# A six-layer local-attention stack on one core: sums of squares on eight array tiles, the value product in two halves of the sequence, and an order of work of its own

**Profiler page.** How to read it: one execution, slowest core, us unless ns; L and a number is a source line. 1 busy time by engine, 2 the same in 40 slices (tenths; PEclk the granted TensorE clock), 3 DMA queues, 4 the chain that set the end, 5 groups by cost and what they waited for, 6 DMA issues and landing times.

```text
span 2149.4 us, 81160 instructions
## 1 busy us (share of the span) xinstructions
PE 1888.2 (88%) x35624; PEld 963.4 (45%) x35624; DVE 1624.3 (76%) x2479; ACT 1401.2 (65%) x2514; POOL 1113.0 (52%) x317
## 2 busy tenths in 40 slices
PE   1386786788999999999998999999999999999986
PEld 0011121124556555455555555554555555555553
DVE  7365473727889888788887888788888788889873
ACT  0032324176878887688777787777877778778772
POOL 8000000017776575666657576665756566576540
PEclk9567676799999999999999999999999999999997
DMA  3321303000000000000000000000000000000001
GB/s 101 59 39 21 62 4 65 6 15 3 4 3 18 22 8 13 4 18 23 8 12 4 18 19 11 5 12 18 18 13 3 14 18 18 13 3 13 3 3 60
DMA packets 27768, 41.46 MB, mean 19 GB/s; under 512 B 2505, under 2 KB 24392, under 8 KB 26568
## 3 DMA queue, kind: packets, MB, share of 16 engines
q1 hardware_dynamic: 27400, 36.05, 7.1%
HBM read 30.61 MB, written 5.24 MB: 17 GB/s over the span
## 4 chain that ended last, share of the span: by engine, by line
PE 71%; issue 22%; POOL 3%; DVE 2%; ACT 2%; DMA 0%; POOLq 0%; ACTq 0%; DVEq 0%
PE Y L311 44%; PE X L311 27%; POOL big L1342 2%; POOL big L1359 1%; ACT big L852 1%; DVE big L1160 0%; ACT big L782 0%; DVE big L1169 0%; ACT big L837 0%; PE X L773 0%; DVE big L1128 0%; DMA scored_out<-rot_sb 0%; ACT big L885 0%; DVE big L1152 0%; DVE X L1133 0%
## 5 line engine op out<-in xcount | busy, mean ns | idle before, releaser
L1367 POOL TENSOR_TENSOR big<-big,rot_sb 128x2048 f32<-128x2048 f32 x96 | 438.7, 4570 | 550.8 <-ACT big L782 550.8
L311 PE MATMUL X<-big 32*64 32x64 f32 (+5 forms) x24984 | 547.3, 222 | 72.7 <-DMA big<-piece_scratch 34.9
L311 PEld LDWEIGHTS X<-big 32*64 32x64 f32 (+3 forms) x24984 | 397.2, 120 | 348.8 <-issue 222.6
L852 ACT ACTIVATE big<-big,negb,rn 128x64 f32<-128x64 f32 x1536 | 523.8, 431 | 4.2 <-DVE negb L1138 3.9
L1376 POOL TENSOR_TENSOR big<-big 128x2048 f32<-128x2048 f32 x96 | 435.3, 4560 | 0.3 <-DVE big L1169 0.3
L782 ACT ACTIVATE big<-Y 128x1024 f32<-128x1024 f32 (+1 forms) x336 | 298.9, 899 | 193.2 <-PE Y L311 159.7
L311 PE MATMUL Y<-xs,slab 128*128 128x512 f32 x768 | 392.9, 635 | 21.2 <-issue 17.2
L1160 DVE TENSOR_TENSOR big<-Y,rot_sb 128x1024 f32<-128x1024 f32 x192 | 234.1, 1219 | 38.4 <-ACT big L782 38.2
L1169 DVE STREAM_SHUFFLE big<-big 128x2048 f32<-128x2048 f32 x96 | 248.6, 2589 | 0.0
L1359 POOL TENSOR_TENSOR big<-big 128x512 f32<-128x512 f32 x16 | 20.3, 1268 | 404.6 <-DVE big L1100 404.6
L311 PE MATMUL Y<-slab,xs 128*32 128x128 f32 x6144 | 201.5, 275 | 29.8 <-issue 21.5
(11 more groups left out here) (108 smaller groups left out, 1898.2 us busy)
## 6 DMA issues: line engine op xcount, KB each, us to landing
slab<-qkv SPq DMA_DIRECT2D x12, 768.0 KB, 4.4
big<-piece_scratch SPq DMA_DIRECT2D x36, 128.0 KB
big<-piece_scratch SPq DMA_DIRECT2D x12, 384.0 KB
piece_scratch<-rot_sb SPq DMA_DIRECT2D x8, 384.0 KB, 2.5
w_sb<-w SPq DMA_DIRECT2D x6, 341.0 KB
wo_sb<-wo SPq DMA_DIRECT2D x12, 128.0 KB, 2.1
wo_sb<-wo SPq DMA_DIRECT2D x24, 64.0 KB, 2.3
big<-x SPq DMA_DIRECT2D x4, 256.0 KB, 3.8
```

The source lines that it names most:

```text
L311: return pe.matmul(o, l, r, start=start, stop=stop, **k)
L852: n = act.activation(seg, seg, ACT.Exp, bias=negb[:, p, w:w + 1], scale=rn[:, par, p, w:w + 1])
L1367: pool.tensor_tensor((uq, uk)[t].rearrange("p (b t) -> p b t", b=B), (qE, kE)[t].rearrange("p (b t) -> p b t", b=B), rot_sb[:, 2 * t + 1:2 ...
```

**Starting point.**

| | before |
|---|---|
| median of 3 timed runs | 2146.12 us (2144.62 to 2149.19) |
| the profiled execution: time / span | 2151.19 us / 2149.4 us |
| TensorE matmuls busy | 1888.2 us (88%), 35624 records |
| VectorE busy | 1624.3 us (76%) |
| ScalarE busy | 1401.2 us (65%) |
| GpSimd busy | 1113.0 us (52%) |
| chain that ended last, by engine | PE 71%, issue 22%, POOL 3%, DVE 2%, ACT 2% |

**Reference program.**

```python
for i in range(6):                                   # x: 4 batches x 512 x 128, float32
    x = attn_layer(shift_tokens(x), Wqkv[i], ...) + x
    x = ffn_layer(shift_tokens(x), ...) + x

def attn_layer(x, Wqkv, qs, ksc, Wo):                # 16 heads of 64
    q, k, v = split_heads(x @ Wqkv)
    q = q / norm(q) * qs ;  k = k / norm(k) * ksc    # the norms need sum(q*q), sum(k*k) per head and token
    q, k = rotary(q), rotary(k)
    sim = q @ k.T * 8                                # windows of 32 tokens: own and previous window
    out = softmax(masked sim) @ v
    return out @ Wo
```

**Modification.** Sums of squares: part 1 of q and k now goes to the partner quadrant (`hh ^ p`), and part 0 and part 1 have a bank each. Four places of the array (64 rows x 32 columns) become eight, each with two matmuls to accumulate instead of four; there are still 16. The read-out on VectorE grows from 128x512 to 128x1024, and its small operands lie in SBUF instead of PSUM. Scores of part 1 and V are laid out to fit, so the output weights load in one transfer instead of three.

Value product: one call covered one part and all 16 windows; now it covers both parts and 8 windows, and matmuls of the two parts alternate. Each call still has 64 matmuls, but they stand on eight places (32 rows x 64 columns) instead of four. Both evacuations now wait for the second call.

```diff
-        sumcols = ((512, 545, 544, 543), (513, 512, 545, 544))
+        sumcols = ((512, 545), (513, 512))
-        ss_t = sb("ss_t", [128, NW, 32])
+        ss_t = sb("ss_t", [128, 2, NW, 32])
+        ss_q, ss_r = mx0[:].rearrange("p h q -> p (h q)"), mneg[:].rearrange("p q h -> p (q h)")
...
+        def heads_v(par, pp, hh):
+            a = slab[:, par, pp, 2, 64 * hh:64 * hh + 64]
+            return bass.AP(a.tensor, a.offset, [list(a.ap[0]), [2 * 3 * 128 + 64 - 128 * hh, 2], [1, 64]])
...
-            def norms(i):
+            def norms(i, out):
                 ...
                 for t in range(2):
-                    for p in range(2):
-                        for pp in range(2):
-                            for hh in range(2):
-                                r, c = slice(64 * hh, 64 * hh + 64), sumcols[hh][2 * t + p]
-                                o = 1024 * p + 512 * pp
-                                n = mm(bank(Y, 1)[64 * pp + 32 * hh:64 * pp + 32 * hh + 32], const_sb[r, c:c + 32],
-                                       (sqq, sqk)[t][r, o:o + 512], start=t + p == 0, stop=t + p == 2)
+                    for pp in range(2):
+                        for hh in range(2):
+                            for p in range(2):
+                                r, c = slice(64 * hh, 64 * hh + 64), sumcols[hh][t]
+                                z, o = 64 * pp + 32 * (hh ^ p), 1024 * p + 512 * pp
+                                n = mm(out[z:z + 32, 512 * p:512 * p + 512], const_sb[r, c:c + 32],
+                                       (sqq, sqk)[t][r, o:o + 512], start=t == 0, stop=t == 1)
...
-            def outputs(i, par, p):
+            def outputs(i, par, half):
                 ...
-                for w in range(NW):
+                for w in range(8 * half, 8 * half + 8):
                     n = 2 * W if w < NW - 1 else W
                     for pp in range(2):
                         for hh in range(2):
-                            r, z = slice(64 * pp + 32 * hh, 64 * pp + 32 * hh + 32), 64 * (hh ^ p)
-                            c, o = 1024 * p + 64 * w + 32, 1024 * p + 512 * pp + W * w
-                            q = mm(X[z:z + 64, o:o + n], V[par][r, w, 64 * p:64 * p + 64], Pt[r, c:c + n],
-                                   start=w == 0, stop=w == NW - 1, skip_group_check=True)
-                q.then_inc(o_mm[p], 1)
+                            r = slice(64 * pp + 32 * hh, 64 * pp + 32 * hh + 32)
+                            for p in range(2):
+                                c, o, z = 1024 * p + 64 * w + 32, 1024 * p + 512 * pp + W * w, 64 * (hh ^ p)
+                                q = mm(X[z:z + 64, o:o + n], V[par][r, w, 64 * p:64 * p + 64], Pt[r, c:c + n],
+                                       start=w == 0, stop=w == NW - 1, skip_group_check=True)
+                q.then_inc(o_mm[half], 1)
...
-                v.transpose(ss_t[:].rearrange("p w c -> p (w c)"), bank(Y, 1)).then_inc(ss_tr, 1)
+                v.transpose(ss_t[:].rearrange("p h w c -> p (h w c)"), src).then_inc(ss_tr, 1)
```

More of the change, by code:

```diff
@@ L493, in scores @@
                 o.then_inc(s_mm[p], 1)
-            def outputs(i, par, p):
-                for k in range(3):
+            def outputs(i, par, half):
+                for k in ((2, 0), (1,))[half]:
                     need(pe, v_ev[k], i + 1)
-                need(pe, pt_ok[p], i + 1)
+                if half == 0:
+                    for p in range(2):
+                        need(pe, pt_ok[p], i + 1)
                 stand(pe)
-                for w in range(NW):
+                for w in range(8 * half, 8 * half + 8):
                     n = 2 * W if w < NW - 1 else W
@@ L557, in quarter @@
                 if Q.on(0):
[L558 to L565, removed]
+                    need(pe, q_cos[0], Q.item(0, 1) + 1)
+                    key(1, Q.batch(0), 0)
+                    need(pe, q_cos[1], Q.item(0, 1) + 1)
+                    key(1, Q.batch(0), 1)
+                if Q.on(-2):
+                    if Q.on(0):
+                        need(pe, nb_ok[1], Q.item(0, 0) + 1)
                     elif Q.on(-1):
                         need(pe, o_ev[1], Q.item(-1, 0) + 1)
[L568 to L573, removed]
+                    elif Q.on(-3):
+                        need(pe, h_ok[2], Q.part(-3) + 1)
+                    else:
+                        need(pe, o_ev[1], Q.item(-2, 1) + 1)
+                    if Q.on(0):
+                        need(pe, nb_ok[1], Q.item(0, 0) + 1)
+                    elif Q.on(-1):
+                        need(pe, o_ev[1], Q.item(-1, 0) + 1)
+                    elif Q.on(-3):
+                        need(pe, z_add, Q.part(-3) + 1)
+                    else:
+                        need(pe, o_ev[1], Q.item(-2, 1) + 1)
+                    spread(Q.part(-2), bank(X, 2, 2))
                 if Q.on(-1):
@@ L577, in quarter @@
                     elif Q.on(-2):
-                        need(pe, c_sq, Q.part(-2) + 1)
-                        need(pe, c_id, Q.part(-2) + 1)
+                        need(pe, vr, VSTEPS * Q.part(-2) + VSTEPS)
                     else:
@@ L585, in quarter @@
                         need(pe, o_ev[0], Q.item(-1, 0) + 1)
+                    if Q.on(-2):
+                        need(pe, t_ok, Q.part(-2) + 1)
+                    elif Q.on(0):
+                        need(pe, nb_ok[1], Q.item(0, 0) + 1)
+                    else:
+                        need(pe, o_ev[1], Q.item(-1, 0) + 1)
                     outputs(Q.item(-1, 1), 1, 0)
                 if Q.on(0):
-                    need(pe, k_cos[1], Q.item(0, 1) + 1)
-                    value(1, Q.batch(0), 1)
+                    need(pe, k_cos[0], Q.item(0, 1) + 1)
+                    norms(Q.item(0, 1), bank(Y, 0, 2))
+                if Q.on(-2):
+                    if Q.on(0):
+                        need(pe, k_cos[1], Q.item(0, 1) + 1)
+                    else:
+                        need(pe, c_sq, Q.part(-2) + 1)
+                        need(pe, c_id, Q.part(-2) + 1)
+                    if Q.on(0):
+                        need(pe, k_cos[1], Q.item(0, 1) + 1)
+                    elif Q.on(-1):
+                        need(pe, y_add, Q.item(-1, 0) + 1)
+                    elif Q.on(-3):
+                        need(pe, h_ok[0], Q.part(-3) + 1)
+                    else:
+                        need(pe, y_add, Q.item(-2, 0) + 1)
+                    hidden(Q.part(-2), 0, bank(Y, 2, 2), Q.depth(-2))
+                if Q.on(-1):
+                    outputs(Q.item(-1, 1), 1, 1)
+                if Q.on(0):
+                    need(pe, ss_tr, Q.item(0, 1) + 1)
+                    value(1, Q.batch(0), 2)
+                    need(pe, ss_tr, Q.item(0, 1) + 1)
+                    value(1, Q.batch(0), 0)
                 if Q.on(-2):
@@ L598, in quarter @@
                     elif Q.on(-3):
-                        need(pe, h_ok[0], Q.part(-3) + 1)
+                        need(pe, h_ok[1], Q.part(-3) + 1)
                     else:
                         need(pe, o_ev[0], Q.item(-2, 1) + 1)
[L602 to L633, removed]
+                    hidden(Q.part(-2), 1, bank(X, 0, 2))
                     if Q.on(-1):
@@ L637, in quarter @@
                         need(pe, t_ok, Q.part(-2) + 1)
[L638 to L644, removed]
+                    hidden(Q.part(-2), 2, bank(X, 2, 2))
                 if Q.on(0):
@@ L647, in quarter @@
                         need(pe, h_ok[0], Q.part(-2) + 1)
+                    else:
+                        need(pe, k_cos[1], Q.item(0, 1) + 1)
+                    value(1, Q.batch(0), 1)
+                if Q.on(1):
+                    if Q.on(0):
+                        need(pe, v_ev[2], Q.item(0, 1) + 1)
+                    if Q.on(0):
+                        need(pe, v_ev[0], Q.item(0, 1) + 1)
+                    query(0, Q.batch(1), 0, Q.part(1), Q.depth(1) if Q.batch(1) == 0 else None)
+                if Q.on(0):
+                    if Q.on(-2):
+                        need(pe, h_ok[2], Q.part(-2) + 1)
+                    elif Q.on(-1):
+                        need(pe, o_ev[1], Q.item(-1, 1) + 1)
+                    else:
+                        need(pe, nb_ok[1], Q.item(0, 0) + 1)
+                    masks(1)
+                if Q.on(-1):
+                    if Q.on(0):
+                        need(pe, v_ev[1], Q.item(0, 1) + 1)
+                    elif Q.on(-2):
+                        need(pe, h_ok[0], Q.part(-2) + 1)
+                    else:
+                        need(pe, v_ev[1], Q.item(-1, 1) + 1)
+                    out_project(Q.item(-1, 1), 1, bank(Y, 2), Q.depth(-1) if Q.batch(-1) == 0 else None)
+                if Q.on(0):
+                    scores(Q.item(0, 1), 1, 1)
+                    if Q.on(-2):
+                        need(pe, h_ok[1], Q.part(-2) + 1)
                     elif Q.on(-1):
@@ L653, in quarter @@
                 if Q.on(1):
```

(172 more changed lines are left out.)

196 lines of the change are left out of this document (40 added, 156 removed).

**Forecast.** The prediction took TensorE to set the pace, with little room on VectorE. From 2146 us it took off 82 (sums of squares) and 48 (value product) and added 38 (new stalls): 2054 us, range 2005 to 2120 us.

**After the run.** The kernel now needs 11.9% more time.

The changed kernel took 2400.52 us (median of 4 runs, 2390.74 to 2403.33) against 2145.61 us before (2144.62 to 2149.19): a ratio of 1.1185, 95% interval 1.1159 to 1.1211. It is 255 us slower.

The account below looks back on a forecast made before the run.

Parts of the forecast that it names:

- TensorE sets the pace before: In the 24 quarters TensorE sets the pace: 271.33 of 283 us busy at clock 0.99, VectorE 234.76 us.
- Sums of squares, 3.4 us a quarter, 82 us in all: Sums-of-squares calls on TensorE: eight places side by side, 3.64 to about 1.9 us, two calls a quarter, 82 us saved.
- Value product, 0.5 us in each of four calls, 48 us in all: Value-product calls on TensorE, 2.07 us each: eight places save a quarter of that, 2 us a quarter, 48 us in all.
- Read-out of the sums doubled: VectorE's 0.72 us read-out of 128x512 doubles, bringing VectorE to about 57.6 us a quarter, against TensorE's 62.4 us.
- New stalls of 1.6 us a quarter, 38 us: Tighter meetings in the new order, key squares before sums and maxima before value product, add 1.6 us a quarter, 38 us.
- The strongest way to the other side: Array runs at most four places at once, work stays as long, tighter waits cost 1 us a quarter: 2170 us; slower 0.10.

**Why the prediction was wrong.**

The prediction was 2054 us with a range of 2005 to 2120 and a chance of 0.86 for faster. The kernel took 2400.52 us.

**The main cause.** With the change, two small operands (128x64) of the inverse root of the sums of squares moved from PSUM to SBUF. Where VectorE's operations of it have all their operands in SBUF, they wait until a running GpSimd operation has ended. Each of the 48 inverse roots had one long wait of that kind: 29 multiplies took 4.46 us instead of 0.23 us, and in the other 19 the seed, the first guess of the root, took 4.41 us instead of 0.22 us. The first scaling waited too, 0.61 us in the mean instead of 0.26 us. The new order starts the inverse root beside GpSimd's 4.5 us sums and puts work for which TensorE waits behind it. Between 500 and 2100 us TensorE stood still for such work by up to 3.6 us at a time, and behind such a stop it worked at half the clock (0.50 granted, four projection records in 3.75 us instead of 1.98 us). With the operands back in PSUM and nearly the same order the kernel took 2210.04 us: 190 of the 255 us. Its 144 multiplies all ran beside a GpSimd operation and took 0.23 us. That run also moved one value call (part of the projection to V) and gave two of them a new wait; the move alone was not run, so 190 us is the placing together with its cure. In the kernel before, with its own order, the same two operands in SBUF cost only 8 us (2155.35 against 2147.17): there VectorE's busy time rose by 40 us, and TensorE hardly waited for it. So it takes both, the place of the operands and the order.

**TensorE sets the pace before.** Right: busy 96% of the stage at a clock of 0.99. In the changed kernel it is 84% at 0.92, and the sum priced array time at full value.

**Sums of squares, 3.4 us a quarter, 82 us in all.** Right for an undisturbed call: 3.64 to 1.95 us. Over the kernel their busy time fell by 41 us (175.6 to 135.0), half of the term, since most calls met a lower granted clock or a pause: the median call took 3.18 us. The Trainium skill, TensorEngine Tiling (Array Packing), section "Tiling Modes", counts eight tiles of 64x32 that can work in parallel; the trace agrees, with a call at 0.54 of its former time when eight places are used instead of four.

**Value product, 0.5 us in each of four calls, 48 us in all.** Right for an undisturbed call too: 2.07 to 1.57 us. Its worth was wrong. Busy time of its main group fell by 31 us (196.6 to 165.3), but TensorE's idle time before those records rose by 79 us (11.4 to 90.8); and in the changed order with the operands in PSUM, four places instead of eight made the calls 0.40 us longer and the kernel no slower (2209.18 against 2210.04 us).

**Read-out of the sums doubled.** Right: 0.72 to 1.25 us, 25 us of VectorE time.

**New stalls of 1.6 us a quarter, 38 us.** This is the step that failed. The measured time is 2400.5 - (2146 - 82 - 48) = 385 us above what the other terms leave, ten times the 38 us. By the two profiles TensorE's busy time fell by 7 us (1888.2 to 1881.3) where the savings were to take 130 off it, and it stood still for 246 us more (507.6 against 261.2): 369 us of the 385. The estimate took VectorE's small operations at their old length. That their operands changed memory stood in the diff, and that GpSimd was busy for 65% of the stage stood in the profile's windows (184.90 of 283 us); neither was put into the sum. In place of the 1.6 us a quarter the runs showed two waits of some 4.4 us a quarter on VectorE, one in each inverse root. Taking them away, with the value call moved, took 211 us off VectorE's busy time and 190 us off the kernel's time.

**The strongest way to the other side.** This was that the array runs no more than four places at once and that tighter waits cost 1 us a quarter. The eight places do run side by side. Tighter waits were the right half, but far too small: a quarter grew by some 9 us (76.9 against 67.8 us) although its array work got shorter.

**What stays open.** With the operands in PSUM and shorter array work the new order is still 63 us slower than before. Easing two of its waits, one at a time, brought at most 7 us, which is within the spread (2202.58 us, the down projection earlier), and nothing (2210.63 us, the inverse root earlier): the waits moved. In these kernels 45 to 51% of the chain that ended last is TensorE and 10 to 14% VectorE, where it was 71% and 2% before. With the operands in PSUM TensorE's busy time is 79 us below that before, but it stands still 137 us longer, and 86 us of that stand before records of the value product (97.7 against 11.4 us). Whether the new order, the new wait for the inverse root, the doubled read-out or the pauses told of below make the 63 us was not separated.

**What to carry to other kernels.**

A small VectorE operand in PSUM can be there for a reason: before moving it to SBUF, look at what GpSimd runs at that moment, and price the operation by the rest of the GpSimd instruction (up to 4.5 us here) and not by its own length (0.23 us). When an engine at 96% gets shorter work, don't price the saving at full value before it is known what TensorE waits for next; a run with the saving undone tells whether it is worth anything. A stall costs more than its length on TensorE where the granted clock halves after it: four projection records took 3.75 us behind one, and 1.98 us at the full clock.

**What the runs showed of the hardware that was not expected.**

- A VectorE operation with one tensor input waits as well when input and output are in SBUF: the seed took 4.40 us beside a GpSimd sum and 0.20 us with none. With its output in PSUM the first scaling took 0.25 us in the mean, beside GpSimd (23 times) and without (25 times). The shuffles and 32x32 transposes, also from SBUF to SBUF, did not wait (shuffles 2574 ns in the mean, 2590 before; transposes of 128x1024 elements 1234 ns beside GpSimd and without).
- TensorE pauses inside long runs of small matmuls, often at the same record of the program. With the operands in PSUM, the first half of the front item's value product goes like this with eight places and then with four:

```profile
1307.48 1.36 PE L313 MATMUL X<-big 32*64 32x64 f32 x104 [1.78 <-issue]
1310.87 0.70 PE L313 MATMUL X<-big 32*64 32x64 f32 x24 [2.02 <-issue]
```
```profile
1308.33 2.51 PE L313 MATMUL X<-big 32*64 32x64 f32 x104 [1.79 <-issue]
1311.71 0.92 PE L313 MATMUL X<-big 32*64 32x64 f32 x24 [0.88 <-issue]
```

From the start to record 105 both take 3.4 us (1310.87 - 1307.48 and 1311.71 - 1308.33), though the records run at different speeds; here the faster array only lengthened the pause. The same record one layer further on pauses again: five times with eight places (1.85 to 2.02 us), but only in two of the five with four places. The kernel before pauses in such calls too, but less: 12 times, 1.34 us at the most, against 21 times here. The queue that brings instructions moved 12 packets, 0.20 MB, in this quarter, one of them in the 1 us before the pause. TensorE may wait for its instructions there, but no run here tested it.
